# A pair of Mamba blocks and a feed-forward: four of 32 products with C on GpSimd, the gate on VectorE, D x on TensorE, and the feed-forward in two equal parts

## The diff under test

There are four parts. First, the four down-projections, which all stood in the second half of a chunk's step, are spread two to a half: 256 rows of the feed-forward are turned, gated and projected down in each half, and the second pair of down-projections lies in the next step (part `tail`), with a further step at the end. The second norm and the store go in two parts of 256 rows, with semaphores of their own. Second, `D x` is no longer added by VectorE but by a matmul with a diagonal matrix, the first of the group that sums `y`. Third, the multiplication with the gate moves from GpSimd to VectorE, where it stands one tick later than the skip did. Fourth, for the units 0, 9, 16 and 24 of a half VectorE's scan writes to `states` instead of `dA`, and GpSimd multiplies them with C, in place. The core of the diff:

```diff
-NORM1_STATS, NORM1_RSTD, NORM1_APPLY = 8, 9, 11
-NORM2_STATS, NORM2_RSTD, NORM2_APPLY = 1, 2, 4
-TURN_TICK = (13, 9)
-G_TICK = [(0, k) for k in (15, 16, 17, 19, 21, 24, 26, 27, 28, 29, 30, 31)] + \
-         [(1, k) for k in (11, 12, 13, 14, 15, 16, 17, 19, 21, 24, 26, 27)]
-W_TICK = [[(1, 0), (1, 1), (1, 2)], [(1, 3), (1, 4), (1, 5)], [(1, 28), (1, 29), (1, 29)], [(1, 30), (1, 31), (1, 31)]]
-DOWN_TICK = [(1, 3), (1, 6), (1, 30)]
+NORM1_STATS, NORM1_RSTD, NORM1_APPLY = 8, 9, (11, 25)
+NORM2_STATS, NORM2_RSTD, NORM2_APPLY = 14, 15, 17
+TURN_TICK = 13
+G_TICK = [(0, k) for k in (14, 16, 17, 19, 20, 22, 23, 24, 27, 28, 31)] + [(1, 0)] + \
+         [(1, k) for k in (14, 15, 16, 17, 19, 20, 22, 23, 24, 27, 28, 29)]
+W_TICK = [[(h, k) for k in ks] for h in (1, 0) for ks in ((2, 3, 4), (8, 10, 12))]
+DOWN_TICK = [(1, 5), (1, 13), (0, 5), (0, 13)]
 D_HOLD = 2
+
+
+
+POOL_UNITS = (0, 9, 16, 24)
+
+
+def products(u, k, by_pool):
+
+    here = sum((i in POOL_UNITS) == by_pool for i in range(k + 1))
+    return u * (len(POOL_UNITS) if by_pool else UNITS - len(POOL_UNITS)) + here
...
-        if TURN_TICK[hh] == k:
-            out += [(k, f"T{2 * hh}", "ffn", None), (k, f"T{2 * hh + 1}", "ffn", None)]
         for tb in range(4):
             for third in range(3):
                 if W_TICK[tb][third] == (hh, k):
-                    out.append((k, f"W{tb}", "ffn", third))
+                    out.append((k, f"W{tb}", "ffn" if tb < 2 else "tail", third))
+        if TURN_TICK == k:
+            out += [(k, f"T{2 * hh}", "ffn", None), (k, f"T{2 * hh + 1}", "ffn", None)]
...
-    if c >= chunks:
-        return {0: {"fin", "ffn"}, 1: {"ffn"}}[h]
+    if c > chunks:
+        return {"tail"} if h == 0 else set()
+    if c == chunks:
+        return {0: {"fin", "ffn", "tail"}, 1: {"ffn"}}[h]
     parts = {"scan"}
+    if c > 1 and h == 0:
+        parts.add("tail")
...
-            def sum_y(u, b, p, first):
+            def sum_y(u, q, b, p, first):
 
                 last_unit = 8 * b + BLK * p + BLK - 1
-                pe.wait_ge(s_prod, u * UNITS + last_unit + 1)
-                if p == 0 and not (first and b == 0):
-                    pe.wait_ge(s_skip, u * 4 + b)
+                pe.wait_ge(s_prod, products(u, last_unit, False))
+                pe.wait_ge(s_pool_prod, products(u, last_unit, True))
+                if p == 0:
+                    if not (first and b == 0):
+                        pe.wait_ge(s_gated, u * 4 + b)
+                    nc.tensor.matmul(y[:, :], d_diag[:, q, b, :], xc[:, q, b, :], start=True, stop=False,
+                                     skip_group_check=True)
                 for j in range(2):
                     for r in range(BLK):
                         slot = (8 * b + BLK * p + r) % SLOTS
-                        last = mm(y[GC * r:GC * (r + 1), :], fold[:, :], states[:, slot, j, :], 2 * p + j, N1)
+                        last = mm(y[GC * r:GC * (r + 1), :], fold[:, :], states[:, slot, j, :], 2 * p + j + 1, N1 + 1)
...
-                    pe.wait_ge(s_norm, (2 * (c - 1) + 1) * TB)
+                    pe.wait_ge(s_norm[0], (c - 1) * TB + 2 * (hh + 1))
...
-                nc.scalar.copy(carry[:, q, BLK * b + r, 2 * p:2 * p + 2], dA[:, k % 2, :, T - 1]).then_inc(s_carry, 1)
+                h = states[:, k % SLOTS, :, T - 1] if k in POOL_UNITS else dA[:, k % 2, :, T - 1]
+                nc.scalar.copy(carry[:, q, BLK * b + r, 2 * p:2 * p + 2], h).then_inc(s_carry, 1)
 
             def half(c, hh):
                 parts = parts_at(c, hh)
...
                     if p == 0:
                         act.wait_ge(s_delta_in[r], 64 * (4 * u + b + 1))
                     if not (early(c, 1) and hh == 0 and k < 2):
-                        act.wait_ge(s_prod, i - 1)
+                        if (k - 2) % UNITS in POOL_UNITS:
+                            act.wait_ge(s_scan, i - 1)
+                        elif k >= 2:
+                            act.wait_ge(s_prod, products(u, k - 2, False))
+                        else:
+                            act.wait_ge(s_prod, products(u - 1, k - 2 + UNITS, False))
...
-                def gate_y(uu, cu, q, b):
-                    pool.wait_ge(s_skip, 4 * uu + b + 1)
-                    freed(pool, MiscJob(cu, q, f"Z{b}", CH))
-                    nc.gpsimd.tensor_tensor(xc[:, q, b, :], xc[:, q, b, :], zs[:, b % 2, :], ALU.mult).then_inc(s_gated, 1)
...
+                def times_c(k):
+                    b, p, r = k // 8, k // 4 % 2, k % 4
+                    if k == next(i for i in POOL_UNITS if i // 4 % 2 == p):
+                        pool.wait_ge(s_c[p], 64 * (u + 1))
+                    pool.wait_ge(s_carry, u * UNITS + k + 1)
+                    slot = states[:, k % SLOTS, :, :]
+                    nc.gpsimd.tensor_tensor(slot, slot, c_rep[:, 2 * p:2 * p + 2, :], ALU.mult).then_inc(s_pool_prod, 1)
+
                 for k in range(UNITS):
                     if "scan" in parts and k + LEAD < UNITS:
                         dbu_of(u, k + LEAD, early(c, 1) and hh == 0)
                     if "front" in parts and k + LEAD >= UNITS:
                         dbu_of(un, k + LEAD - UNITS, early(c, 0))
-                    if hh == 0 and not early(c, 2) and k == NORM2_RSTD:
-                        rstd_steps(1, c - 2)
-                    if k == 5 and "fin" in parts:
-                        gate_y(u - 1, c - 1 + hh, qn, 3)
-                    if k in (13, 21, 29) and "scan" in parts:
-                        gate_y(u, c, hh, (k - 13) // 8)
+                    if "scan" in parts and k - 2 in POOL_UNITS:
+                        times_c(k - 2)
...
+            for q in range(NQ):
+                for b in range(DT):
+                    nc.vector.tensor_scalar(d_diag[:, q, b, :], ident[:, :], d_skip[:, q, b:b + 1], None, ALU.mult)
...
-            def y_skip(uu, q, b):
+            def gate_y(uu, cu, q, b):
+                freed(dve, MiscJob(cu, q, f"Z{b}", CH))
                 dve.wait_ge(s_sum, uu * QUADS + 2 * b + 2)
-                nc.vector.scalar_tensor_tensor(xc[:, q, b, :], xc[:, q, b, :], d_skip[:, q, b:b + 1], y[:, :],
-                                               ALU.mult, ALU.add).then_inc(s_skip, 1)
+                nc.vector.tensor_tensor(xc[:, q, b, :], y[:, :], zs[:, b % 2, :], ALU.mult).then_inc(s_gated, 1)
...
-                    last = nc.vector.tensor_tensor_scan(dA[:, k % 2, j, :], dA[:, k % 2, j, :], states[:, k % SLOTS, j, :],
+                    h = states[:, k % SLOTS, j, :] if k in POOL_UNITS else dA[:, k % 2, j, :]
+                    last = nc.vector.tensor_tensor_scan(h, dA[:, k % 2, j, :], states[:, k % SLOTS, j, :],
                                                         carry[:, hh, BLK * b + r, n1:n1 + 1], ALU.mult, ALU.add)
...
-                    if k > 0 and "scan" in parts:
+                    if k > 0 and "scan" in parts and k - 1 not in POOL_UNITS:
                         times_c(u, k - 1)
                     if "scan" in parts:
                         scan(k, 1)
-                    if hh == 0 and not early(c, 2) and k == NORM2_STATS:
-                        j = down_out(c - 1, 1, 3)
-                        freed(dve, j)
-                        norm_stats(1, c - 2)
-                    if k == 3 and "fin" in parts:
-                        y_skip(u - 1, qn, 3)
-                    if k in (11, 19, 27) and "scan" in parts:
-                        y_skip(u, hh, (k - 11) // 8)
+                    for tb in range(4):
+                        if DOWN_TICK[tb] == (hh, k) and ("ffn" if tb < 2 else "tail") in parts:
+                            last_down = down_out(c, hh, tb)
+                    if "tail" in parts and k == NORM2_STATS or "ffn" in parts and hh == 1 and k == NORM2_STATS:
+                        freed(dve, last_down)
+                        norm_stats(1, *norm2_of(c, hh))
+                    if k == 4 and "fin" in parts:
+                        gate_y(u - 1, c - 1 + hh, qn, 3)
+                    if k in (12, 20, 28) and "scan" in parts:
+                        gate_y(u, c, hh, (k - 12) // 8)
```

More of the change, by code:

```diff
@@ L192, in mamba_pair_ffn_kernel @@
         d_skip = sb("d_skip", [P, NQ, DT])
+        d_diag = sb("d_diag", [P, NQ, DT, P])
         gate_up_w = sb("gate_up_w", [P, GU_SLOTS, 2, KD, P])
@@ L256, in mamba_pair_ffn_kernel @@
         s_prod = sem("C_times_h_done")
+        s_pool_prod = sem("C_times_h_done_by_pool")
         s_sum = sem("y_summed")
-        s_skip = sem("y_with_skip_ready")
         s_carry = sem("carry_saved")
@@ L277, in mamba_pair_ffn_kernel @@
         s_gated = sem("y_gated")
[L278 to L281, removed]
+        s_stats = [sem(f"norm{w}_stats") for w in (1, 2)]
+        s_mv = [sem(f"norm{w}_mean_var") for w in (1, 2)]
+        s_rstd = [sem(f"norm{w}_rstd_steps") for w in (1, 2)]
+        s_norm = [sem(f"norm{w}_applied") for w in (1, 2)]
         s_gth = sem("gate_tanh_ready")
@@ L304, in over_chunks @@
             step(CH)
```

(94 more changed lines are left out.)

8 lines of the change are left out of this document (2 added, 6 removed).

## The computation

```python
def _mamba(x, in_w, conv_w, conv_b, xproj_w, dt_w, dt_b, A_log, Dp, out_w):
    xh, z = jnp.split(jnp.einsum('bld,ed->ble', x, in_w), 2, axis=-1)
    xc = jax.nn.silu(causal_conv4(xh, conv_w) + conv_b)
    dt, Bm, Cm = jnp.split(jnp.einsum('bld,ed->ble', xc, xproj_w), [32, 48], axis=-1)
    delta = jax.nn.softplus(jnp.einsum('blr,dr->bld', dt, dt_w) + dt_b)
    dA = jnp.exp(delta[..., None] * -jnp.exp(A_log))
    dBu = delta[..., None] * Bm[:, :, None, :] * xc[..., None]
    # at every row: h = h * dA + dBu;  ys = sum over the 16 states of h * C
    y = ys + xc * Dp
    y = y * jax.nn.silu(z)
    return jnp.einsum('bld,od->blo', y, out_w)

x = _layernorm(x + concat(_mamba(x[:, :256]), _mamba(flip(x[:, 256:]))))
h = jax.nn.silu(x @ wg.T) * (x @ wu.T)          # 1536 wide, int weights / 127
out = _layernorm(x + h @ wd.T)
```

## Baseline

| what | value |
|---|---|
| median of 3 runs | 4766.6 us |
| profiled execution, time | 4769.01 us |
| profiled execution, span | 4767.1 us |
| VectorE (DVE) busy | 4329.8 us, 91% |
| GpSimd (POOL) busy | 3801.6 us, 80% |
| TensorE (PE) busy | 3723.7 us, 78% |
| ScalarE (ACT) busy | 2941.4 us, 62% |
| mean granted TensorE clock | 0.901 |
| chain that ended last, by engine | PE 34%, DVE 26%, POOL 17%, issue 12% |

### Its profile

The page is one execution under the profiler, slowest core; times in us unless marked ns, Lnnn a source line. Parts: engine busy times, 40 slices in busy tenths (PEclk is TensorE's granted clock), DMA queues, the critical chain, the costliest instruction groups (busy, mean ns, idle before and its releaser), DMA issues.

```text
span 4767.1 us, 60207 instructions
## 1 busy us (share of the span) xinstructions
PE 3723.7 (78%) x14592; PEld 2106.0 (44%) x14592; DVE 4329.8 (91%) x4525; ACT 2941.4 (62%) x6242; POOL 3801.6 (80%) x2316
## 2 busy tenths in 40 slices
PE   2446978878797887978788697887879788797878
PEld 0113534445353544535445353544535354453555
DVE  2999999999999999999999999999999999999951
ACT  4566666666666667666666766666666666766521
POOL 4888888798887888888888888878888888888731
PEclk6677989989898998989999898998989899898989
DMA  4544545554444544445454454555445455444522
GB/s 131 165 130 134 157 137 157 155 159 131 143 148 137 166 148 138 142 146 152 142 169 141 127 158 138 147 158 162 130 128 156 135 158 152 148 137 143 156 77 75
DMA packets 332317, 680.80 MB, mean 143 GB/s; under 512 B 86848, under 2 KB 88128, under 8 KB 331904
## 3 DMA queue, kind: packets, MB, share of 16 engines
q1 hardware_dynamic: 331904, 676.19, 48.0%
HBM read 583.58 MB, written 92.27 MB: 142 GB/s over the span
## 4 chain that ended last, share of the span: by engine, by line
PE 34%; DVE 26%; POOL 17%; issue 12%; SPq 5%; ACT 4%; DMA 2%; DVEq 1%; POOLq 0%; ACTq 0%
PE misc L463 31%; DVE dA L927 13%; POOL states L812 10%; DVE states L937 7%; POOL tmp L824 3%; PE y L463 3%; SPq L395 2%; DMA gate_up_w<-gu_scratch 1%; SPq L376 1%; ACT dA L619 1%; POOL xc L831 1%; DVE misc L973 1%; DVE misc L966 1%; DVE hid L959 1%; ACT tmp L642 1%
## 5 line engine op out<-in xcount | busy, mean ns | idle before, releaser
L812 POOL TENSOR_TENSOR states<-dd_rep,b_rep 128x1024 f32<-128x1024 f32 x1024 | 2404.8, 2361 | 488.0 <-PE y L463 486.4
L927 DVE TENSOR_TENSOR_SCAN dA<-dA,carry,states 128x512 f32<-128x512 f32 x2048 | 2592.3, 1277 | 90.9 <-ACT dA L619 81.3
L619 ACT ACTIVATE dA<-dd_rep,a_neg 128x512 f32<-128x512 f32 x2048 | 1331.4, 684 | 974.2 <-DVE states L937 918.4
L463 PE MATMUL misc<-xnT,gate_up_w 128*128 128x256 f32 x6144 | 1487.7, 400 | 208.7 <-DVE dd L976 132.8
L463 PEld LDWEIGHTS misc<-xnT,gate_up_w 128*128 128x128 f32 x6144 | 1208.3, 200 | 589.1 <-issue 246.5
L937 DVE TENSOR_TENSOR states<-dA,c_rep 128x1024 f32<-128x1024 f32 x1024 | 1233.2, 1204 | 0.0
L463 PE MATMUL y<-states,fold 128*32 128x512 f32 x4096 | 569.3, 679 | 548.6 <-DVE states L937 548.6
L463 PE MATMUL misc<-down_w,hid 128*128 128x512 f32 x1536 | 681.2, 595 | 20.7 <-DVE hid L959 20.7
L463 PE MATMUL misc<-x_in,in_w 128*128 128x512 f32 x1024 | 530.7, 646 | 98.6 <-ACT xnT L714 56.8
L463 PEld LDWEIGHTS y<-states,fold 128*32 128x32 f32 x4096 | 115.8, 118 | 884.9 <-issue 615.1
L463 PEld LDWEIGHTS misc<-down_w,hid 128*128 128x128 f32 x1536 | 288.0, 190 | 390.7 <-issue 385.1
(11 more groups left out here) (63 smaller groups left out, 2954.9 us busy)
## 6 DMA issues: line engine op xcount, KB each, us to landing
dd_rep<-dd_scratch SPq DMA_DIRECT2D x4096, 64.0 KB, 2.1
gate_up_w<-gu_scratch SPq DMA_DIRECT2D x384, 512.0 KB, 4.1
dd_scratch<-dd SPq DMA_DIRECT2D x128, 512.0 KB, 5.2
b_rep<-bc_scratch SPq DMA_DIRECT2D x256, 128.0 KB, 2.8
c_rep<-bc_scratch SPq DMA_DIRECT2D x256, 128.0 KB, 3.2
x_in<-xT_dram SPq DMA_DIRECT2D x32, 512.0 KB, 5.2
res<-x_dram SPq DMA_DIRECT2D x16, 1024.0 KB, 5.4
out_dram<-xn SPq DMA_DIRECT2D x16, 1024.0 KB, 4.4
```

The costliest lines, as they stand in the source:

```text
L463: return nc.tensor.matmul(out_, lhsT, rhs, start=(k == 0), stop=(k == n - 1), skip_group_check=True)
L619: nc.scalar.activation(dA[:, k % 2, j, :], dd_rep[:, r, 0, :], ACT.Exp, scale=a_neg[:, hh, BLK * b + r, 2 * p + j:2 * p + j + 1]).then_inc ...
L812: nc.gpsimd.tensor_tensor(states[:, k % SLOTS, :, :], dd_rep[:, r, 1, :].unsqueeze(1).broadcast_to([P, 2, T]), b_rep[:, 2 * p:2 * p + 2, : ...
L927: last = nc.vector.tensor_tensor_scan(dA[:, k % 2, j, :], dA[:, k % 2, j, :], states[:, k % SLOTS, j, :], carry[:, hh, BLK * b + r, n1:n1 ...
```

## Expected

It took VectorE's order of work to bound the steady stretch, closely followed by TensorE in second halves. 4767 us, less 165 us over 30 halves, plus 15 us at the end, gave about 4617 us, range 4525 to 4725 us.

## On the chip

Change in run time: +2.7%.

The changed kernel takes 4896.12 us (median, 4890.58 to 4908.48), the kernel before 4768.93 us beside it: a ratio of 1.0274, 95% interval 1.0261 to 1.0288, so 127 us slower. The profiled execution's span is 4890.3 us.

A forecast was written before the change was run, and what follows sets the result against it.

The forecast's parts named there:

- That price: On GpSimd, per half: four products of 2.36 us come in, four gates of 1.28 us go; 118 becomes 122 us.
- the steady stretch ends by VectorE's order of work: Steady halves: VectorE's order binds, TensorE closely following in the second; VectorE loses 4.5 us, halves take 132.5 instead of 138.
- The baseline: Steady stretch before the change: a chunk takes 276 us, two halves of 138 us, the first bound by VectorE, 136.26 us busy.
- GpSimd's busy time: GpSimd in each half: giving up four gates and taking four products turns 118 us into 122 us.
- The strongest way to the other side: Each half: GpSimd keeps 20 us of waiting and becomes the bound, 142 us, about 4900 us total; slower had chance 0.09.
- The feed-forward in two equal parts: Down-projections in both halves: TensorE gets 113 us in each, 116 with diagonal matmuls; each half takes 132.5 us, not 138.
- The charge of 15 us for the end: Last chunk's end: the second pair of down-projections stands ahead of the final feed-forward, adding 15 us.
- Moving the gate to VectorE and D x to TensorE: On VectorE, the gate replaces the skip one for one at the same size; TensorE goes from 113 to 116 us.
- The diagonal matmul: On TensorE in each half: four diagonal matmuls at 0.65 us make 113 us into 116 us.

## Review

### Why the prediction was wrong

**The main cause.** The kernel became slower because four products per half, 2.36 us each, came onto GpSimd, whose dBu, convolution and softplus results the other engines wait for in order. With the products cut to 8 of their 512 columns, and every wait, scan and VectorE's saving as in the changed kernel, it took 4825 us instead of 4896 us: GpSimd's time alone costs 71 of the 127 us (ratios of 1.0118 and 1.0274 to the kernel before, each within 0.003). The Trainium skill, "GPSIMD Engine Reference", section 3.1, puts GpSimd at 1.96 times VectorE's time for an elementwise addition of two fp32 inputs; the trace agrees for the product with C, 2360 against 1205 ns. That price was in the forecast. What it displaces was not.

**The step that failed: "the steady stretch ends by VectorE's order of work", so 4.5 us less on VectorE per half shorten it.** With all 32 products on VectorE the kernel took 4829 us, with four taken off VectorE and put nowhere (but for 8 columns) 4825 us. The two do not differ (ratios of 1.0120 and 1.0118 to the kernel before, each within 0.003): 125 us less of VectorE's work (4322.8 to 4198.2 us busy) bought nothing measurable beside the rest of the change, where 4.5 us in each of 30 halves, 135 us, were to be saved. The saved time turned into waits: between these two kernels VectorE's ticks 0 to 3 got shorter (14.0 and 14.6 us in first and second halves to 13.9 and 13.5 us) and ticks 4 to 7 longer (16.1 and 16.9 to 20.4 and 18.6 us), since ScalarE waited there for TensorE's second input projection and handed dA over late. That projection starts 21.7 us into a first half in the one and 26.0 us in the other (means of twelve), since the load of x_in for it is issued 19.0 and 18.9 us after GpSimd's last dBu of the old half, however early VectorE gets to the new one.

**The baseline was misread.** The prediction took a chunk as 276 us from two stretches of 138 us that did not end at the halves' borders. Cut at the first scans, the kernel before has halves of 137.9 and 144.3 us, and in one second half of 144.5 us VectorE is busy for 133.06 us, 11 us less than the half takes. VectorE at 99% can have bound only the first halves, and even they got longer, from 137.9 to 140.4 us, when products, gate and D x moved while the feed-forward stayed as it was (4846 us in all).

**GpSimd's busy time was forecast right, and that it fits was not.** 122 us a half were forecast; the trace shows 122.26 and 125.26 us of 145.2 and 144.1 us. A sum of busy time says that this fits. It did not fit in its place: in ticks 8 to 19 of a half GpSimd is idle for 1.0 and 1.2 us in the changed kernel, and it was for 0.4 and 2.1 us in the kernel before, where this could have been read. Its idle time lies where it waits for TensorE's sums (586.6 us in all). A product in the full stretch delays the convolution by its own length: from the 8-column products to full ones, ticks 13 to 15 went from 13.7 to 15.7 us in first and from 13.7 to 15.6 us in second halves. Ticks 16 to 19 took 1.2 and 0.9 us of that back, so these seven ticks hold 1.8 of the 4.7 us that a chunk lost between the two kernels; 2.1 us lie in ticks 20 to 31. When the product of unit 9, which stands in the full stretch, was alone put back on VectorE, 24 us came back; with that of unit 24, which stands in tick 26, it was 26 us.

**A second path was not seen at all: the order of loads.** SyncE issues all loads in one order and waits in it for GpSimd's progress. The load of x_in, issued 4.6 us into a first half in the changed kernel against 0.4 us with the products on VectorE, is the last of them, and TensorE's 10.46 us of down-projection, moved to ticks 2 to 4, stands between the first projection that waits for it and the second. Moving one load of B behind x_in brought 33 us (4863.6 us), by ScalarE's waits for the projections (217 to 182 us); the load landed only 0.2 us earlier in first halves and 0.6 us in second ones, so how the order brought the 33 us was not settled. Nor do the products alone make x_in late: with the feed-forward in two parts alone it is issued 5.3 us into a first half, and that kernel took 4783 us.

**The strongest way to the other side was half right.** It said that GpSimd keeps its waits of about 20 us a half, becomes the bound, and that the time ends at 4900 us; all ways to a slower kernel got 9%. GpSimd's idle time was 22.9 and 18.8 us in two halves of the changed kernel, and it took 4896 us. But the waits are not fixed. With the products cut to 8 columns GpSimd had 8.5 us less to do in a half, its idle time rose to 30.3 and 24.7 us, and the halves became only 1.8 and 2.9 us shorter. So GpSimd's work counts in part of the half and not in all of it, and that the number fits so well is luck: it also left out 61 us that the other parts cost.

**The terms beside it.** The feed-forward in two equal parts was to make both halves gain alike. Alone it took 4783 us, 15 us more than before: halves of 142.3 and 141.0 us, no shorter in sum (283.3 against 282.2 us), though from the last scan to the end it is 10.8 us less (176.9 against 187.7 us). The charge of 15 us for the end had the wrong sign: in the whole change it is 10 us less. Moving the gate to VectorE and D x to TensorE cost 46 us on top of the feed-forward (4829 us) where the forecast had it free. Two things are seen in that kernel's trace. The diagonal matmul was sized too small: it was taken at the 0.65 us of one record, but a matmul of this shape stands as two records, and the 128 of them took 193.7 us, 1.5 us each, so 6 us a half and not 2.6. And TensorE's sum waits for the gate, which stands a tick later than the skip did, here 4.46 us in tick 29. The wait begins at 2644.26 us and ends at 2648.72 us. The granted clock is 1.00 (2.4 GHz) up to 2647.70 us and 0.52, about the lower of its two levels (1.2 GHz), from there:

```profile
2643.00:2647.70 4.70, 1.26 (x6) 0.76 (x4) 4.70 (x5) 4.28 (x10) 4.70 (x3) 1.00 0.46 130
2647.70:2653.30 5.60, 4.58 (x16) 1.10 (x18) 5.57 (x8) 1.87 (x6) 4.12 (x4) 0.52 0.95 273
```

The sum of this tick:

```profile
2648.72 2.08 PE L500 MATMUL y<-xc,d_diag 128*128 128x512 f32 x2 [4.46 <-DVE xc L948]
2650.73 3.64 PE L489 MATMUL y<-states,fold 128*32 128x512 f32 x16
```

It takes 5.6 us in all. In the kernel with the feed-forward alone the sum of the same tick, after a wait of 3.42 us, took 2.56 us at a granted clock of 0.73. That the 46 us are made of these two was not tried by itself. GpSimd, without the gates, had 155 us less to do than with the feed-forward alone, and its waits for TensorE's sums grew from 545.8 to 730.8 us. With the four products on GpSimd the same part of the change costs nothing (4915 us without it, 4896 us with it, not clear of noise); that this is because it takes four gates of 1.28 us off GpSimd was not tried by itself.

### What to carry to other kernels

Work moved off the busiest engine is worth what the waits show in the stretch concerned, and costs what the receiving engine's next results are worth to those who wait for them; a receiver that was 80% busy before had 0.4 us of room in twelve ticks of a first half where a part of the work was put. So look for the receiver's idle time around the place, by timeline, and ask who waits in order behind its next instruction, loads included. And cut stretches at the period's own borders before calling an engine the bound.

### What was not expected of the hardware

A single fp32 matmul of 128x512 stands as two records, in the input projection of 655 ns each in the mean, so a count of records is not a count of matmuls: 16 records were one sum of 8 matmuls. A sum of this size took 1.92 us at a granted clock of 1.00, and 3.64 us at 0.50 after TensorE had waited 8.17 us; the diagonal matmul took 1.02 us at the one and 2.08 us at the other. Instructions of GpSimd and VectorE did not slow each other by the change: a product took 2360 ns on GpSimd and 1205 ns on VectorE, a scan 1279 ns with its result in PSUM and 1272 ns with it in SBUF.
